# Attention loop reordered on TensorE and ScalarE: row transposes behind the value products, logits behind the next scores

### What does this kernel compute?

```python
x = x + attention(ctx, ctx, layernorm(x), mask, Wv, Wk, Wq, Wo, bo)   # x: [2, 512, 128]
flat = layernorm(x).reshape(1024, 128)
logits = flat @ router_w.T                                            # 8 experts
topk_p, topk_i = top_k(softmax(logits), 2)
topk_w = topk_p / topk_p.sum(-1)
for e in range(8):
    out += square(relu(flat @ w_fc[e].T)) @ w_proj[e].T * combine[:, e:e+1]
x = x + out + square(relu(flat @ shared_fc.T)) @ shared_proj.T
```

### What does the change do?

The order of calls inside the loop changes on ScalarE (first hunk) and TensorE (second and third hunk). On ScalarE the eviction of the transposed probabilities comes first, ahead of the eviction of the attention rows (even units) and of the norm (odd units), and the exponential comes ahead of the eviction of the normalised row. On TensorE the row transpose goes behind the products with values, the logits of a tile behind the scores of the next unit, the attention transpose behind the probability transposes, and the projection behind the products with values; the ranks come behind the probability transposes. The last logits of the loop are taken right after it. No instruction is added or removed, and VectorE's and GpSimd's orders stay.

```diff
--- before.py
+++ after.py
@@ -608,15 +608,15 @@
                     if k == QLAG:
                         act.wait_ge(xt_done, NT)
                         act.activation(xn_t[:, 1, :], ps[:, MISC_BANK, :], ACT.Copy).then_inc(xn_read, 1)
+                if k >= 1:
+                    read_transposed(k - 1)
+                if k >= QLAG and k % 2 == 0:
                     read_attn(q)
                 if k > QLAG and k % 2 == 1:
                     norm(q, 0, xn2_done)
-                if k >= 1:
-                    read_transposed(k - 1)
+                exps(k)
                 if k > QLAG and k % 2 == 1:
                     read_xn2(q)
-                exps(k)
-                if k > QLAG and k % 2 == 1:
                     copy_rows(q)
                 if k == ROUTED:
                     gap_exps(0)
@@ -1105,26 +1105,22 @@
                     transpose_x(3)
                 if VT_AT <= k < VT_AT + 3:
                     transpose_v(k - VT_AT)
+                if k > QLAG and k % 2 == 0:
+                    logits(q - 1)
+                if k >= 1:
+                    transpose_probs(k - 1)
                 if k == ROUTED:
                     ranks(0)
-                elif k >= QLAG and k % 2 == 0:
+                if k >= QLAG and k % 2 == 0:
                     transpose_attn(q)
-                if k >= 1:
-                    transpose_probs(k - 1)
+                if k >= 2:
+                    pv(k - 2)
+                if k >= QLAG and k % 2 == 0:
+                    project_out(q)
                 if k > QLAG and k % 2 == 1:
                     transpose_xn2(q)
-                if k == ROUTED:
-                    transpose_attn(q)
-                elif k >= QLAG and k % 2 == 0:
-                    project_out(q)
-                if k >= 2:
-                    pv(k - 2)
-                if k > QLAG and k % 2 == 1:
-                    logits(q)
                 if k == VT_AT + 2:
                     transpose_x1()
-                if k == ROUTED:
-                    project_out(q)
 
             def first_shared(b):
                 return 0 if b == 0 else LAST_BLOCKS
@@ -1199,6 +1195,7 @@
                                      rhs=wt[:, FF + f * P:FF + (f + 1) * P], start=(f == 0), stop=(f == FT - 1))
                 last.then_inc(down_done, 1)
 
+            logits(NT - 3)
             transpose_probs(NU - 1)
             transpose_attn(NT - 2)
             pv(NU - 2)
```

### What does the profiler show before the change?

The page is one execution under the profiler, slowest core; times in us unless marked ns, Lnnn a source line. Parts: engine busy times, 40 slices in busy tenths (PEclk is TensorE's granted clock), DMA queues, the critical chain, the costliest instruction groups (busy, mean ns, idle before and its releaser), DMA issues.

```text
span 157.9 us, 3039 instructions
## 1 busy us (share of the span) xinstructions
PE 138.7 (88%) x1030; PEld 114.2 (72%) x1030; DVE 83.6 (53%) x218; ACT 73.5 (47%) x154; POOL 72.6 (46%) x125
## 2 busy tenths in 40 slices
PE   6897999999888899999999656699999999999680
PEld 2444876666666686947999646399999999998280
DVE  0779975767776776458772110133334343631724
ACT  3127566455446547377153310345555565545500
POOL 4498922112055774021067777274445454546300
PEclk9999999999999999999999995569999999999998
DMA  4943793695300112967301118933868111810062
GB/s 100 288 148 133 213 279 136 181 243 149 120 4 0 34 38 69 270 227 248 113 28 41 51 51 217 287 137 108 239 205 246 59 37 34 274 57 25 2 165 83
DMA packets 15246, 21.08 MB, mean 133 GB/s; under 512 B 1890, under 2 KB 11238, under 8 KB 15232
## 3 DMA queue, kind: packets, MB, share of 16 engines
q1 hardware_dynamic: 13184, 18.28, 40.1%
q0 software_dynamic: 1472, 2.14, 4.1%
q10 hardware_dynamic: 576, 0.47, 0.9%
HBM read 16.20 MB, written 5.60 MB: 138 GB/s over the span
## 4 chain that ended last, share of the span: by engine, by line
PE 54%; DVE 11%; another core or an unknown queue 9%; POOL 9%; issue 7%; ACT 5%; DMA 4%; POOLq 0%; ACTq 0%; DVEq 0%
PE ps L1198 16%; PE ps L1185 15%; PE ps L1049 6%; POOL slots_dram L525 3%; DVE s_max L735 3%; PE ps L949 3%; DMA g_area<-y_dram 2%; PE ps L1023 2%; PE ps L1155 2%; POOL rstd L408 2%; ACT n_area L627 2%; ACT rows L592 2%; PE ps L1170 2%; DMA y_dram<-x_area,g_area 1%
## 5 line engine op out<-in xcount | busy, mean ns | idle before, releaser
L886 DVE TENSOR_TENSOR hid<-n_area 128x512 f32<-128x512 f32 x38 | 26.3, 693 | 46.8 <-ACT n_area L627 25.4
L540 POOL DMA_INDIRECT y_dram<-x_area,g_area x30 | 30.1, 1004 | 24.6 <-ACT x_area L643 18.0
L627 ACT ACTIVATE n_area<-ps 128x512 f32<-128x512 f32 x38 | 22.7, 597 | 30.9 <-PE ps L1185 17.5
L1198 PE MATMUL ps<-w,hid 128*128 128x128 f32 x128 | 19.0, 296 | 4.4 <-ACT x_area L643 4.2
L525 POOL DMA_INDIRECT slots_dram<-rows,slot x16 | 16.6, 1038 | 13.5 <-DVE rows L807 8.1
L1198 PEld LDWEIGHTS ps<-w,hid 128*128 128x128 f32 x128 | 17.2, 209 | 5.1 <-issue 4.5
L1049 PE MATMUL ps<-v_area,p_area 128*128 128x72 f32 x160 | 19.9, 271 | 0.0
L1049 PEld LDWEIGHTS ps<-v_area,p_area 128*128 128x128 f32 x160 | 19.1, 192 | 0.1
L1185 PE MATMUL ps<-v_area,p_area 128*128 128x128 f32 x112 | 17.2, 294 | 1.9 <-issue 1.9
L1185 PEld LDWEIGHTS ps<-v_area,p_area 128*128 128x128 f32 x112 | 15.3, 207 | 2.8 <-issue 2.8
L1185 PE MATMUL ps<-v_area,w 128*128 128x128 f32 x128 | 17.1, 276 | 0.0
(11 more groups left out here) (147 smaller groups left out, 174.7 us busy)
## 6 DMA issues: line engine op xcount, KB each, us to landing
p_area<-w_all SPq DMA_DIRECT2D x14, 512.0 KB, 4.3
w<-w_all SPq DMA_DIRECT2D x9, 512.0 KB, 4.0
g_area<-slots_dram SPq DMA_DIRECT2D x7, 264.0 KB, 3.3
slots_dram<-empty SPq DMA_DIRECT2D x1, 1122.0 KB, 9.4
slots_dram<-empty SPq DMA_DIRECT2D x1, 858.0 KB, 7.7
x_area<-x SPq DMA_DIRECT2D x2, 256.0 KB, 3.3
y_dram<-x_area,g_area POOLq DMA_INDIRECT x30
g_area<-y_dram SPq DMA_DIRECT2D x2, 192.0 KB
```

Of the source, the lines that this page charges most:

```text
L540: pool.indirect_dma_start(out=y_dram, out_offset=bass.IndirectOffsetOnAxis(ap=xg[:, i, ID:ID + 1].bitcast(U32), axis=0), in_=y_sb[:, i % Y ...
L627: act.activation(r[:, u % RSLOTS, :], ps[:, UP_BANK[u % UPBANKS], :], ACT.Relu).then_inc(relu_done, 1)
L886: dve.tensor_tensor(hid[:, u % HSLOTS, :], r[:, u % RSLOTS, :], r[:, u % RSLOTS, :], ALU.mult)\
L1198: last = pe.matmul(ps[:, Y_BANK[i % 2], 0:D], lhsT=hid[:, u % HSLOTS, f * P:(f + 1) * P], rhs=wt[:, FF + f * P:FF + (f + 1) * P], start=(f ...
```

### What were the times without the change?

| | |
|---|---|
| time, median of 3 runs | 160.46 us (159.2 to 160.57) |
| profiled execution, its own time | 159.91 us |
| its span in the trace | 157.9 us |
| TensorE (PE) busy | 138.7 us, 88% of the span |
| VectorE (DVE) busy | 83.6 us, 53% |
| ScalarE (ACT) busy | 73.5 us, 47% |
| GpSimd (POOL) busy | 72.6 us, 46% |
| attention loop, about | 10 to 66 us of the span |

### What happened to the run time?

Change in run time: +10.1%.

| | before | changed kernel |
|---|---|---|
| time, median of 10 runs | 160.54 us | 176.57 us (175.0 to 177.88) |
| ratio | | 1.101 (95% interval 1.096 to 1.106) |
| profiled execution, its own time | 159.91 us | 173.58 us |
| its span in the trace | 157.9 us | 171.6 us |
| mean granted clock over the span | 0.964 | 0.871 |

What follows compares the result with a forecast made beforehand. The prediction took a ring run once per pair of units, not TensorE alone, to bound the kernel between about 20 and 66 us. Terms -0.3 + 0.2 + 0.7 = +0.6 us gave 161.0 us, range 159.3 to 162.4.

Steps and rivals of the forecast that it cites:

- The slide of 1.2 us: At the routed unit, logits come behind the scores, so top search, rank copy and attention transpose slide by about 1.2 us.
- plus 0.2 us: Net cost at the routed unit, after probability transposes moved ahead of the ranks give back most of the 1.2 us.
- the products with values hide part of the wait for the normalised row: In the loop's pairs, products ahead of the row transpose should hide TensorE's 0.61 us wait; about 0.4 us idle remains.
- ScalarE's eviction ahead of the norm gives the gain back: ScalarE evicts transposed probabilities (0.68 us) before norms (0.49 us); a pair takes 6.8 to 6.9 us, early pairs gain nothing.
- the later pairs give back 0.3 us: Later pairs of the loop, stretched to 7.1 us by GpSimd's scatters, lose 0.3 us of time once.
- the wait for the last exponential and the row eviction costs 0.7 us: At the loop's end, last probability transposes start about 3.3 us after the last scores against 2.6, plus 0.7 us.
- The sum without the clock: Over the whole kernel, -0.3 (later pairs) + 0.2 (routed unit) + 0.7 (loop's end) = +0.6 us, reaching the end.
- The strongest way to the other side: Eviction and norm interleave better, TensorE's wait vanishes in five pairs, 0.4 us each: about 158.6 us; over 1% faster 0.18.

### Why was the prediction wrong?

The main cause is the granted clock of TensorE. In the changed kernel it fell from 2.4 to 1.2 GHz at about 45.6 us, inside the routed unit (unit 10), and stood there until 86 us, through the rest of the attention loop, and the kernel took 176.57 us against 160.54. What let it fall is a hole at the routed unit: ahead of the attention transpose TensorE, which had done only small rank products since 42.21 us, idles 1.27 us for VectorE's copy of the ranks. With five products of zeros put into that hole, and the new order kept everywhere, the kernel took 162.75 us; with the same five products 7 us ahead of it, 170.9 to 179.3 us. With the old kernel changed at that one unit alone, two of four runs took 178.1 us and the other two 165.7 and 169.7 us.

- **That TensorE runs at full clock whatever the order: wrong, and the step that failed.** The sum took every duration from rows at a granted clock of 1.00 and held it for the new order; the clock was no term of it and no rival. The slide of 1.2 us of the top search, the rank copy and the attention transpose against the scores was forecast, and the trace has 1.3 us: the attention transpose starts 2.84 us after the end of unit 10's scores in place of 1.52, and waits 1.27 us in place of 0.62. It was priced as lost time, plus 0.2 us. That price is right while the clock holds: with the hole filled, the row transposes on both sides of the routed unit stand 8.89 us apart (40.25 and 49.14 us) against 8.64 before (39.44 and 48.08 us). What the slide cost beside it was the clock, some 14 us. One pair of units takes 11.65 us at the lower level against 6.88 us at the higher, 4.8 us more. The trace of before had a warning that went unheeded: at 95 to 100 us the granted clock is 0.53, and it falls there inside a wait of 3.00 us that ends at 96.28 us. Seven runs in 38 of the old kernel took 173.0 to 173.9 us as well, which its first three did not show.

The Trainium skill (TensorE: Matmul & The Clock Gate, Part 1: The HAM clock gate) says that "the default state is throttled, and activity releases the throttle", and lists an idle level of 1.2 GHz and a busy one of 2.4. The trace agrees on the two levels, 0.50 and 1.00 in every stretch without a change. It does not bear out the release: from 46 to 86 us the profile shows TensorE busy for 39.63 of 40 us, and the clock stayed at half. Here the measurement decides.

- **That the products with values hide part of the wait for the normalised row, and ScalarE's eviction ahead of the norm gives the gain back: right in the pace, and in part by luck.** A pair was forecast at 6.8 to 6.9 us, from 6.5 us of TensorE's own work and 0.4 us of idle time; the row transposes at full clock stand 6.84 and 6.88 us apart, against 6.77 us before. The chain does run through the eviction and the norm. But TensorE idles only 0.14 us a pair, and its busy time grew, from 6.49 to 6.70 us (from one row transpose to the next, 25.88 to 32.67 us before, 26.27 to 33.11 us changed). In the chain the two logits products take 0.32 us behind the scores in place of 0.17 us behind the products with values. The reorder gains nothing in its pairs even when the clock holds.
- **That the later pairs give back 0.3 us: little of it came.** With the hole filled, the row transposes behind the routed unit stand 7.00 and 6.92 us apart, against 7.13 and 6.86 before: 0.07 us gained in all.
- **That the wait for the last exponential and the row eviction costs 0.7 us at the end of the loop: right in kind, somewhat small.** With the hole filled, the last probability transposes start 3.6 us after the last scores end (61.1 to 64.7 us), against 2.5 us in the kernel before (61.0 to 63.5), and TensorE idles 1.07 us ahead of the last logits for the row's eviction behind the last exponential. That is 1.1 us.
- **The sum without the clock: +0.6 us forecast, +0.8% measured** (1.008, interval 1.002 to 1.014, with the hole filled, some 1.2 us). The other terms were off by 0.4 us at most; none of them had the size of the clock's.
- **The strongest way to the other side** was taken to be a gain of 2 us from the interleaving. The strongest way out of the range lay on the slow side and was not named.

Open stays what decides in a single execution. With two products in the hole and 0.82 us of idle left, the mean clock was below 0.86 in two of 11 runs and 0.932 or more in seven; with 1.27 us it was below 0.88 in every run of the changed kernel, but 0.927 in one of the four runs of the old kernel with the one unit changed. Open too is when the loop's own work raises the clock: in the profiled execution of the changed kernel it did not in 40 us, in that of the old order with the one unit changed it did after 10 us. The other executions have no trace.

### What carries over to other kernels?

When a reorder slides one wait of TensorE against its work, price that wait twice: as lost time, and as a possible fall of the granted clock, whose cost is everything behind it at half speed until the level returns (here some 14 us for a wait that grew by 0.65 us). Look in the trace of before for the places where the engine waited and the clock fell or just held, and run the kernel often enough to see whether it falls in some executions already. A busy share near 100% with the clock at 0.5 is not a full engine. A few products of zeros in the hole tell whether the clock is the cause (176.57 to 162.75 us here), and so does the old order in that one place: with the routed unit and the one ahead of it put back, four runs took 160.98 to 166.95 us.

### What did the runs show of the hardware?

- A wait of 1.27 us, behind 0.66 us with nothing but small products, was followed by the fall about 1.5 us after its end, while TensorE was busy again (42.21, 44.14 and about 45.6 us; the last is an estimate from the mean clock of 0.81 between 45 and 46 us). One has to look ahead of the fall, not at it.
- Waits of 0.62 us at 43.54 us and 1.05 us at 48.08 us, with 3.5 us of work between, left the clock at 1.00 in the profiled execution of the kernel before.
- At half clock a group of ten products with values takes 2.04 us against 1.07 to 1.13 us, and the four score products 1.33 us against 0.72 us, while ScalarE's evictions of the transposes (0.70 us) and VectorE's maximum pass (0.79 us) keep their length. So the waits of the loop all but vanish, and TensorE alone sets the pace: it is busy 39.63 of 40 us.
- The clock that fell at the hole came back at 86 to 87 us in the changed kernel and in the one with the products 7 us ahead of the hole, and near 84 us with two products in the hole, each time behind the loop. With sixteen products added inside the loop it came back at 56.5 us.
